# Moving the layer-1 experts between attention batches 5 and 6, and adding their rows to the stream by accumulating transfers

### What is the reference?

```python
xn = _layernorm(x, axis=-1)
x = x + _L1_attn_ref(xn, ...) + _L1_ffn_ref(xn, ...)

def _L1_ffn_ref(x, gate_w, w1, b1, w2, b2):   # 8 experts, 128 -> 512 -> 128
    logits = x_flat @ gate_w.T
    probs = jax.nn.softmax(logits / TEMPERATURE, axis=-1)
    topk_probs, topk_idx = jax.lax.top_k(probs, 2)
    hidden = jax.nn.relu(jnp.einsum('th,ehf->tef', x_flat, w1) + b1[None])
    all_out = jnp.einsum('tef,efh->teh', hidden, w2) + b2[None]
    gathered = jnp.take_along_axis(all_out, topk_idx[:, :, None], axis=1)
    return jnp.sum(gathered * topk_probs[:, :, None], axis=1)
```

### Which lines change?

The attention functions take a range of batches. Batches 0 to 4 run first, then the experts, then a fourth barrier, then batches 5 to 7. The experts' buffers now lie inside the part of the attention's arena that is free at that cut (`c_p`, which is not, moves out of it), and the ring of hidden tiles has three buffers instead of four. The gate of each row travels with it in column 128 of `sorted1`: GpSimd writes it into `xr_all` before each of the two rounds of scatters. `ffn_dve` multiplies each tile's result by it, in a second instruction that waits for the first. The stage at the end is gone: once all scatters to `ydram` have landed, GpSimd issues two accumulating transfers for each batch, 256 KB each, that add `ydram` to `x_all`, the second after the first, for batches 5, 6, 7 and then 0 to 4. SyncE stores batches 0 to 4 in order as soon as their two have landed, then 5 to 7 after their attention. `ffn_sp`, `ffn_pe` and `ffn_act` are otherwise the same, moved down in the file. Cut to its core:

```diff
             g.wait_ge(s_slot, layer + 1)
             g.wait_ge(s_xn, B * (layer + 1))
             g.wait_ge(s_pre[layer], 16)
+            if layer and not choice:
+                g.tensor_copy(xr_all[:, :, C:C + 1], gate[:, 0, :].unsqueeze(2)).then_inc(s_ids, 1)
+                g.wait_ge(s_ids, 1)
             for t in range(NT):
                 if layer:
                     g.wait_ge(c_sxr, (choice * NT + t) // 3 + 1)
...
         c_lg = view(S)
+        c_p = [view(512) for _ in range(2)]
+        between = at[0]
         c_lsx = [view(512) for _ in range(2)]
         c_sx = [view(512) for _ in range(2)]
-        c_p = [view(512) for _ in range(2)]
         c_pp = [view(512) for _ in range(2)]
         c_pc = [view(512) for _ in range(2)]
         c_lp = [view(512) for _ in range(2)]
         c_lpT = [view(512) for _ in range(2)]
+        between_end = at[0]
         c_rem = view(T * LAT)
...
+        M1 = 5
+        z_add = [sem(f"z_add{b}") for b in range(B)]
         uses_of = ring_uses()
...
-        def attn1_pe(pe):
+        def attn1_pe(pe, lo, hi):
...
-            for name in first:
-                project(name, 0)
-            emptied(pe, "V", 0)
-            emptied(pe, "G", 0)
-            routing_pe(pe, 1)
-            scores(0)
-            pe.wait_ge(s_rt, 6)
-            for b in range(B):
+            if lo == 0:
+                for name in first:
+                    project(name, 0)
+                emptied(pe, "V", 0)
+                emptied(pe, "G", 0)
+                routing_pe(pe, 1)
+                scores(0)
+                pe.wait_ge(s_rt, 6)
+            for b in range(lo, hi):
...
-            for name in ("remT", "remo", "cbT", "out"):
-                remote(name, B - 1)
-
-        def attn1_act(act):
+            if hi == B:
...
             def latent_turned(b, t):
+                if b == M1 and t == 0:
+                    rows_out(act)
                 o, free = filled(act, f"LT{t}", b)
...
                 o, free = filled(v, "out", b)
+                if b >= M1:
+                    v.wait_ge(z_add[b], 32)
                 xb = x_all[:, b * T:(b + 1) * T, :]
                 v.tensor_tensor(xb, xb, o.rearrange("p (t c) -> p t c", t=T), ALU.add).then_inc(free, 1)
...
+        start_views(between)
+        RING = 8
+        FX = 4
+        f_xb = [view(FX * ROW).rearrange("p (j c) -> p j c", j=FX) for _ in range(RING // FX)]
+        f_x = [f_xb[r // FX][:, r % FX, :] for r in range(RING)]
+        f_xT = [view(P) for _ in range(2)]
+        f_w1 = [view(F) for _ in range(4)]
+        f_hT = [view(F) for _ in range(3)]
+        assert at[0] <= between_end - RING * C
+        start_views(between_end - RING * C)
+        f_y = [view(C) for _ in range(RING)]
+        f_id = [sb(f"f_id{r}", [P, 2], I32) for r in range(RING)]
+        f_xTp, f_xTr, f_hp, f_hTr, f_yp, f_yr, f_idr, f_yb = (
+            sem(n) for n in "f_xTp f_xTr f_hp f_hTr f_yp f_yr f_idr f_yb".split())
+        f_ld = [sem(f"f_ld{h}") for h in range(RING // FX)]
+        f_sc = [sem(f"f_sc{r}") for r in range(RING)]
+        f_w = [sem(f"f_w{r}") for r in range(4)]
...
+        def rows_out(eng):
+
+            for r in range(RING):
+                eng.wait_ge(f_sc[r], 16 * ((NT1U - r - 1) // RING + 1))
...
+        def ffn_dve(v):
+            def step(k):
+                t = tile(k, 1)
+                if t:
+                    n, u, rr = t
+                    rows_here(v, rr, u)
+                    if u:
+                        v.wait_ge(f_sc[rr], u * 16)
+                    v.tensor_copy(f_id[rr][:, :], f_x[rr][:, C:C + 2].bitcast(I32)).then_inc(f_idr, 1)
+                t = tile(k, -2)
+                if t:
+                    n, u, rr = t
+                    e = expert_of(v, n)
+                    v.wait_ge(f_yp, n + 1)
+                    if u:
+                        v.wait_ge(f_sc[rr], u * 16)
+                    v.tensor_tensor(f_y[rr], psum[:, 6 + rr % 2, 0:C],
+                                    b2_bc[:, bass.ds(e, 1), :].rearrange("p a f -> p (a f)"),
+                                    ALU.add).then_inc(f_yb, 1)
+                    v.wait_ge(f_yb, n + 1)
+                    v.tensor_scalar(f_y[rr], f_y[rr], f_id[rr][:, 0:1].bitcast(F32), None,
+                                    ALU.mult).then_inc(f_yr, 1)
+
+            steps(1, 2, step)
+
+        def ffn_pool(g):
+
...
+                    g.indirect_dma_start(out=ydram, out_offset=bass.IndirectOffsetOnAxis(
+                        ap=f_id[rr][:, 1:2], axis=0), in_=f_y[rr], in_offset=None,
+                        bounds_check=ydram.shape[0] - 1, oob_is_err=False).then_inc(f_sc[rr], 16)
...
         def ids1(g):
 
             g.wait_ge(s_sc, 16 * NT * 2)
             g.iota(xr_all[:, :, C + 1:C + 2].bitcast(I32), pattern=[[P, NT], [0, 1]], base=NT * P,
                    channel_multiplier=1).then_inc(s_ids, 1)
-            g.wait_ge(s_ids, 1)
-
-
-        start_views()
-        Z = 4
-        z_y = [view(2 * S).rearrange("p (k t c) -> p k t c", k=2, t=T) for _ in range(Z)]
-        z_ld = [sem(f"z_ld{r}") for r in range(Z)]
-        z_s = sem("z_s")
-        z_x = sem("z_x")
+            g.tensor_copy(xr_all[:, :, C:C + 1], gate[:, 1, :].unsqueeze(2)).then_inc(s_ids, 1)
+            g.wait_ge(s_ids, 3)
+
+
+        def last_pool(g):
+
+            rows_out(g)
+            for b in list(range(M1, B)) + list(range(M1)):
+                if b == M1 - 1:
+                    _, _, free, n = slot_of("out", b)
+                    g.wait_ge(free, n)
+                for k in range(2):
+                    if k:
+                        g.wait_ge(z_add[b], 16)
+                    g.dma_start(x_all[:, b * T:(b + 1) * T, :], y_v[:, k, b * T:(b + 1) * T, :],
+                                accum_op=ALU.add).then_inc(z_add[b], 16)
 
         def last_sp(sp):
-            sp.wait_ge(s_phase, 9)
-            for r in range(RING):
-                sp.wait_ge(f_sc[r], 16 * ((NT1U - r - 1) // RING + 1))
-
-            def load(b):
-                for k in range(2):
-                    sp.dma_start(z_y[b % Z][:, k, :, :], y_v[:, k, b * T:(b + 1) * T, :]).then_inc(z_ld[b % Z], 16)
-
-            for b in range(Z):
-                load(b)
-            for b in range(B):
-                sp.wait_ge(z_x, b + 1)
-                if b + Z < B:
-                    load(b + Z)
+            for b in list(range(M1)) + list(range(M1, B)):
+                sp.wait_ge(z_add[b], 32)
+                if b >= M1:
+                    _, _, free, n = slot_of("out", b)
+                    sp.wait_ge(free, n)
                 sp.dma_start(out_v[:, b * T:(b + 1) * T, :], x_all[:, b * T:(b + 1) * T, :]).then_inc(s_out, 16)
             sp.wait_ge(s_out, 16 * B)
...
-        def last_act(act):
...
-        def last_dve(v):
...
             ids1(g)
             scatter_pool(g, 1, 1, sorted1)
             ffn_pool(g)
+            last_pool(g)
 
         @block.scalar
         def _(act):
...
             phase_end(act, 2)
             act.wait_ge(c_init, 1)
             act.wait_ge(s_l1, 1)
-            attn1_act(act)
+            attn1_act(act, 0, M1)
             phase_end(act, 3)
             ffn_act(act)
-            last_act(act)
+            phase_end(act, 4)
+            attn1_act(act, M1, B)
 
         @block.vector
         def _(v):
...
             norm_dve(v, 1)
             phase_end(v, 2)
             v.wait_ge(c_init, 1)
-            attn1_dve(v)
+            attn1_dve(v, 0, M1)
             phase_end(v, 3)
             v.wait_ge(s_w3, 48)
             ffn_dve(v)
-            last_dve(v)
+            phase_end(v, 4)
+            attn1_dve(v, M1, B)
 
         @block.tensor
         def _(pe):
...
             pe.wait_ge(c_init, 1)
             pe.wait_ge(s_l1, 1)
             pe.wait_ge(s_lgu, 2)
-            attn1_pe(pe)
+            attn1_pe(pe, 0, M1)
             phase_end(pe, 3)
             pe.wait_ge(s_w3, 48)
             ffn_pe(pe)
+            phase_end(pe, 4)
+            attn1_pe(pe, M1, B)
 
 
 # ---- launch: one core; inputs and outputs as the reference has them ----
```

More of the change, by code:

```diff
@@ L218, in build @@
         s_l1 = sem("s_l1")
+        s_ids = sem("s_ids")
         def alone(eng):
@@ L1512, in attn1_pe, with attn1_act @@
                     project(name, b + 1)
-            for name in ("remT", "remo", "cbT", "out"):
-                remote(name, B - 1)
-        def attn1_act(act):
+            if hi == B:
+                for name in ("remT", "remo", "cbT", "out"):
+                    remote(name, B - 1)
+        def attn1_act(act, lo, hi):
             def queries(b):
@@ L1578, in remote @@
                     act.activation(dst, o[:, 0:T * LAT if name == "remT" else S], ACT.Copy).then_inc(free, 1)
-            queries(0)
-            keys(0)
-            window_values(0)
-            pooled_rows(0)
-            routing_act(act, 1)
-            gates(0)
-            latent_queries(0)
-            probs(0, 0)
-            probs(0, 1)
```

(184 more changed lines are left out.)

### What does the profiler show before the change?

One profiled execution on the slowest core, in us unless ns is written; L12 is line 12 of the kernel. 1 busy time (PEld: TensorE's weight loads), 2 busy tenths in 40 slices (PEclk: granted clock), 3 DMA queues, 4 the chain that ended last, 5 costly groups with the idle time before them and its releaser, 6 DMA issues.

```text
span 679.5 us, 19883 instructions
## 1 busy us (share of the span) xinstructions
PE 508.8 (75%) x7212; PEld 420.2 (62%) x7216; DVE 403.3 (59%) x1082; ACT 288.8 (42%) x746; POOL 251.1 (37%) x303
## 2 busy tenths in 40 slices
PE   6929948687616673888878778788767999999930
PEld 2926737676503652465656546565557999999930
DVE  6578857657419848958796877879751111111127
ACT  1405733334310140434443445444324666666634
POOL 6064571565576000643333524000001555555530
PEclk9658957897776566768989999899977999999985
DMA  9998013433312400110000101000005666666639
GB/s 244 233 251 152 31 51 113 131 118 122 108 46 62 156 2 0 42 34 22 31 26 27 38 22 35 2 4 3 4 1 195 206 202 213 215 204 205 196 101 280
DMA packets 80237, 70.12 MB, mean 103 GB/s; under 512 B 7604, under 2 KB 65779, under 8 KB 80142
## 3 DMA queue, kind: packets, MB, share of 16 engines
q1 hardware_dynamic: 70976, 55.06, 29.1%
q0 software_dynamic: 6624, 12.70, 5.9%
q10 hardware_dynamic: 2542, 1.08, 0.7%
HBM read 22.73 MB, written 23.22 MB: 68 GB/s over the span
## 4 chain that ended last, share of the span: by engine, by line
PE 54%; DVE 21%; ACT 8%; issue 6%; DMA 5%; POOL 3%; ACTq 1%; SPq 1%; DVEq 0%; POOLq 0%
PE psum L1163 10%; PE psum L1174 9%; PE psum L558 3%; ACT arena L1534 3%; PE psum L1393 2%; PE psum L1448 2%; DVE arena L1666 2%; PE psum L848 2%; DVE arena L1643 2%; DVE arena L1646 2%; PE psum L970 2%; PE psum L1438 2%; DVE psum L1640 2%; PE psum L1358 2%; DMA arena<-ydram 2%
## 5 line engine op out<-in xcount | busy, mean ns | idle before, releaser
L690 POOL DMA_INDIRECT sorted<-xr_all,slot x96 | 95.2, 992 | 162.8 <-DVE arena L1646 124.6
L1233 POOL DMA_INDIRECT ydram<-arena,f_id x71 | 69.7, 982 | 164.2 <-DVE f_id L1209 157.0
L1194 ACT ACTIVATE arena<-psum,b1T 128x128 f32<-128x128 f32 x284 | 81.2, 368 | 42.4 <-PE psum L1163 42.4
L1217 DVE TENSOR_TENSOR arena<-psum,b_bc 128x128 f32<-128x128 f32 x71 | 20.7, 292 | 111.8 <-PE psum L1174 111.8
L1163 PE MATMUL psum<-arena 128*128 128x128 f32 x568 | 77.0, 280 | 0.2 <-ACT arena L1187 0.2
L1174 PE MATMUL psum<-w,arena 128*128 x568 | 74.8, 275 | 0.0
L1163 PEld LDWEIGHTS psum<-arena 128*128 128x128 f32 x568 | 70.8, 196 | 0.6 <-ACT arena L1187 0.6
L1174 PEld LDWEIGHTS psum<-w,arena 128*128 128x128 f32 x568 | 69.0, 192 | 0.0
L1562 ACT ACTIVATE arena<-arena 128x512 f32<-128x512 f32 x32 | 20.1, 630 | 81.1 <-DVE arena L1646 81.1
L1416 PE MATMUL psum<-arena 128*128 128x128 f32 (+3 forms) x64 | 26.7, 528 | 33.0 <-DVE arena L1683 16.3
L833 POOL DMA_INDIRECT ydram<-arena,g_id x40 | 40.8, 1021 | 11.2 <-issue 10.7
(11 more groups left out here) (283 smaller groups left out, 1156.9 us busy)
## 6 DMA issues: line engine op xcount, KB each, us to landing
arena<-arena SPq DMA_DIRECT2D x71, 256.0 KB, 2.4
arena<-sorted SPq DMA_DIRECT2D x28, 260.0 KB, 3.1
arena<-ydram SPq DMA_DIRECT2D x24, 256.0 KB, 4.2
arena<-mix SPq DMA_DIRECT2D x40, 128.0 KB, 2.0
sorted<-pre_row SPq DMA_DIRECT2D x1, 4680.0 KB, 28.6
sorted<-pre_row SPq DMA_DIRECT2D x1, 2600.0 KB, 20.7
x_all<-in_L_attn_x_dram SPq DMA_DIRECT2D x8, 256.0 KB, 6.2
arena<-in_L_ffn_w_dram SPq DMA_DIRECT2D x1, 2048.0 KB, 9.9
```

What stands on the lines that cost most here:

```text
L690: g.indirect_dma_start(out=dst, out_offset=bass.IndirectOffsetOnAxis(ap=slot[:, choice, t:t + 1], axis=0), in_=xr_all[:, t, :], in_offset= ...
L1194: ins = act.activation(f_hT[rr % 4][:, j * P:(j + 1) * P], psum[:, 2 + rr % 2, j * P:(j + 1) * P], ACT.Relu, bias=b1T[:, bass.ds(e * FC + ...
L1233: g.indirect_dma_start(out=ydram, out_offset=bass.IndirectOffsetOnAxis(ap=f_id[rr][:, :], axis=0), in_=f_y[rr], in_offset=None, bounds_che ...
```

### How long did it take before?

| what | before |
|---|---|
| median of 3 runs | 678.85 us |
| the profiled execution's own time | 681.26 us |
| span of that profile | 679.5 us |
| mean granted TensorE clock | 0.842 |
| PE busy | 508.8 us (75%) |
| DVE busy | 403.3 us (59%) |
| ACT busy | 288.8 us (42%) |
| POOL busy | 251.1 us (37%) |
| chain that ended last, by engine | PE 54%, DVE 21%, ACT 8%, issue 6%, DMA 5%, POOL 3% |

### What was expected?

The chain attention (DVE softmax), experts (TensorE), combine sets the end: 679.5 - 27.7 = 651.8 us, plus two cuts of about 1.5, some 3 for the last scatter and 5.5 for the last store, gives 663 us, 8 in 10 between 654 and 686.

### Did it help?

Run time went down by 3.1%.

The changed kernel takes 660.86 us, the median of 10 runs (655.27 to 666.61). The kernel before took 681.4 us in the 10 runs beside them (676.08 to 687.12). The ratio is 0.9685, with a 95% interval of 0.964 to 0.9731: 3.1% faster. The ratio leaves out the few executions of either kernel that fell in the chip's slower state, so it is not exactly 660.86 / 681.4.

A forecast was written before the change was run, and what follows sets the result against it.

The forecast's parts named there:

- the whole stage behind the last expert matmul: Combine at the kernel's end, matmul array idle: scatters landing, loads, gating, stores; the change takes out its 27.7 us.
- 16 transfers of 5.2 us each: GpSimd's accumulating transfers under attention batches 5 to 7: serialised pairs fit only just in 87.2 us, done with attention.
- The feared case: Combine transfers: each takes twice a load, 8.4 us; 16 take 150 us, kernel ends about 727 us; slower had 0.12.
- The plain load of 4.2 us: Profile figure for landing the same 256 KB by plain load, a basis for judging the accumulating transfers' length.
- two cuts: Barriers where attention is split around the experts: about 1.5 us each added back.
- the last scatters: After the experts: ScalarE waits for the last scatter to land, some 3 us after the barrier, added back.
- the last store: At the kernel's end: issue and 4.3 us of landing, 5.5 us with its end, added back.
- a span, 679.5 us: Profiled span of the kernel before, from which 27.7 us were subtracted to give 651.8.
- second DVE instruction per tile: Gating in DVE's step per expert tile, where DVE idles 1.54 us before its addition; no time added.
- unchanged in length: Rest of the attention, batches 5 to 7, moved behind the experts: still 87.2 us to the last stream addition.

### Why was the prediction right?

The prediction gave 663 us, between 654 and 686, faster by over 2% at 0.62. The kernel took 660.86 us, 3.1% faster. The mechanism was right; that the number came within some 2 us is in part luck, as the terms below show.

**The main cause: the combine went under attention that has to run anyway.** The prediction took the whole stage behind the last expert matmul, 27.7 us, out of the chain. In the profiles, what stands behind the last compute shrank from 27.75 to 2.76 us, a saving of 25.0 us; 7.1 us came back elsewhere, which leaves the 17.9 us between the two spans. Neither half of the change does it alone. With the cut in the attention but the old combine at the end, the kernel took 678.83 us, 0.5% below the kernel before. With gates and transfers as changed but the experts last, it took 718.93 us, 5.4% above it. Only together do they give 660.86 us. With the transfers left out it took 658.7 us, which cannot be told from that. No run put the old combine, with its loads and DVE's additions, under the attention; how much of the gain needs the accumulating transfers stays open.

**The transfers fit, as predicted.** The forecast put 16 transfers of 5.2 us each against 87.2 us of attention. They took 55.2 us from first to last issue plus one landing, some 60 us against 92.4 us of cover. The rate was better than forecast because the second transfer of one batch and the first of the next are issued together, so only one landing in two is waited for: a batch takes about 7.0 us (seven from 577.39 to 626.70 us), where the forecast had 10.4. The cover does count. With the cut behind batch 7, so that 31.7 us of attention follow the experts, the kernel took 691.44 us, 30.6 us more than with the cut behind batch 5.

**The feared case stayed away.** It was that an accumulating transfer takes twice a plain load, 8.4 us. It takes 5.0 us from issue to landing in the median, and 4.6 with no attention beside it. The plain load of 4.2 us that the forecast started from was itself a mixed figure: the median of 24 in the kernel before, of which the 16 of the combine, in a burst, took 4.6, and the 8 of layer 0, with few others beside them, 3.2. In the changed kernel these 8, of the same size and from the same tensor `ydram`, take 3.1. An accumulating transfer takes 1.5 to 1.6 times as long as these, so it is dearer than a quiet plain load, but it stays well under 8.4 us. The Trainium skill ("DMA: Bandwidth & Descriptors", section "Anatomy of one DMA — SWDGE (gpsimd) path") fits a transfer from GpSimd as 2.0 us plus its bytes at 436 GB/s; by that 256 KB would take 2.6 us, an estimate. This transfer took 4.6 to 5.0 us, and the measurement decides. The section does not say that its fit is for accumulating ones, and no run here has a plain one of this size from GpSimd.

**The terms that came back.** The forecast gave back 11.5 us: two cuts at 1.5 each, 3 for the last scatters, 5.5 for the last store. In the profiles 9.9 us came back (7.1 and the 2.76 of the end), from other terms: three that were too high hid one that was missing. The sum also starts from a span, 679.5 us, and was given as a time; the kernel's own time is 1.8 us above its span in both profiles.

- The two cuts are almost free. The forecast had 1.5 us for each. The stretch to the end of batch 5 and the experts together took 1.9 us more than before, but 0.8 of it is DVE's last addition and gating, which the count before puts behind the experts. To their last matmul the experts took 140.8 us from the end of batch 5, against 140.5 before and 140.5 with the cut alone, where the second DVE instruction per tile is not there. So that instruction, which the forecast put at nothing because DVE was idle, cost some 0.3 us at most.
- The wait for the last scatters, 3 us in the forecast, cost nothing. ScalarE did wait 1.67 us for them, but DVE reached the window subtraction of batch 6 in 8.72 us from its first matmul, against 8.65 us before.
- The last store took 2.76 us, not 5.5. The 4.3 us that the forecast took from the profile was a median of eight stores amid a burst of loads; in the kernel after the median is 2.8.
- What the forecast left out: it let the rest of the attention follow "unchanged in length", and it took 92.4 us instead of 87.2. DVE's busy time there is the same, 66.3 against 66.2 us; PE's rose from 67.8 to 72.1, at a granted clock of 0.88 against 0.94. Without the transfers the stretch was 88.7 us at 0.93, and with the old combine 88.0 us at 0.94. Of the 5.2 us, 1.4 lie in the last 8 us and stand there without the transfers too. The other 3.8 lie in the first 57 us of the stretch, where most of the transfers run. They could be theirs, or chance: another batch of the changed kernel, with no accumulating transfer beside it, took 31.82 us at 0.88, against 29.63 us at 1.00 in the kernel before. One profile of each doesn't settle which, and the timed runs, 0.9685 with and 0.9663 without, are too coarse at 0.5 to 0.7% each.

### What carries over to other kernels?

A last stage that leaves TensorE idle can be worth nearly its whole length (here 25.0 of 27.75 us, of which 7.1 came back elsewhere) if independent work can be held back to cover it; the question is not what the stage costs but whether its engines and queues are free in the cover. Here a combine that takes 63.5 us in the open replaced one of 27.75 us and won, since three attention batches of 87 us used GpSimd not at all and the DMA engines for 1% of the time. Size the cover against the hidden stage before choosing the cut: behind three batches the transfers were done about 27 us before the attention, behind one batch the span ended 36 us after it.

When a duration is read from a row, ask what ran beside it. The store's 4.3 us belonged to the crowded tail that the change takes away, and so did most of the plain loads behind the 4.2 us.

### What was not expected of the hardware?

- An accumulating transfer from HBM into SBUF took 4.6 to 5.0 us in the median for 256 KB, issue of 1.34 us on GpSimd included. That is near the 4.6 us of plain loads in a burst, and 1.5 to 1.6 times the 3.1 us of plain loads with few others beside them. It hardly slows beside busy DVE and PE: 16 of them took 55.2 us from first to last issue under attention, 52.0 us in the open.
- Executions of the changed kernel went with their granted clock, if not closely: 655.27 us at a mean of 0.865, 658.43 at 0.864, 662.32 at 0.845. So a 5 us difference between two stretches of two profiles, with PE's busy time up and DVE's unchanged, is of the size of that spread.
